# Retention attention: scores of 16 heads in two rounds over four row groups and four banks, with values, state and gate in other PSUM banks

### What does this kernel compute?

```python
q = h @ q_w
k = h @ k_w * scaling
v = h @ v_w
g = h @ g_w
qr = theta_shift(q, sin, cos)
kr = theta_shift(k, sin, cos)
qk = jnp.einsum('bhsd,bhtd->bhst', qr, kr) * mask      # decay for i >= j, else 0
denom = jnp.clip(jnp.abs(jnp.sum(qk, axis=-1, keepdims=True)), 1.0, None)
qk = qk / denom
o = jnp.einsum('bhst,bhtd->bhsd', qk, v_h)
o = rms(o)
o = jax.nn.silu(g) * o
o = o @ out_w
x = residual + o
```

### What does the change do?

The two loops over halves of the heads become two rounds, one for each tile of 128 tokens. A round makes the scores of all 16 heads, with the row group g (which 32 partitions of qT and kT) as the inner loop, and each row group writes a bank of its own, two in `xps` and two in `yps`. Four masks follow each round, and one semaphore count stands for a round. `scm` grows to 16 heads. All values come behind both rounds, those of the first half into `yps`, those of the second into `xps`. State products move to the banks of the q and k projections, the value projection of tile 1 and both gate projections get banks of their own, and the waits follow. The moving operand of a values matmul has 132 columns where it had 128: two heads of 33, each followed by 33 zeros. ScalarE copies the values of both tiles ahead of the two gates.

```diff
--- before.py
+++ after.py
@@ -32,7 +32,7 @@
 DH = D // H
 HG = P // DH
 HALF = H // 2
-VW = P
+VW = 2
 F = 2048
 NE = 16
 TOPK = 4
@@ -71,7 +71,7 @@
 
         NW = 5
         whl = sb("attn_w_halves", [P, 2, NW, KC, D], F32R)
-        scm = sb("scores_masked_sb", [P, HALF, 2 * P])
+        scm = sb("scores_masked_sb", [P, H, 2 * P])
         causal = sb("causal", [P, P])
         turns = [[sb(f"{n}_{t}", [P, ST, D]) for t in ("cos", "sin")] for n in ("q", "k")]
         rnw = sb("retn_w", [P, KC])
@@ -87,7 +87,7 @@
 
         wraw = [scm[:, :, :].rearrange("p h n -> p (h n)")[:, 0:KC * D].rearrange("p (k n) -> p k n", k=KC),
                 qk[:, :, :, :].rearrange("p w s d -> p (w s) d")]
-        v = sb("v_and_ones", [P, ST, H, VW])
+        v = sb("v_and_ones", [P, ST * H + 1, VW, DH + 1])
         gate = sb("gate_rows", [P, ST, D])
         o = sb("o_and_denom", [P, ST, H, DH + 1])
         on = sb("o_normed", [P, ST, D])
@@ -175,8 +175,9 @@
             def _(pool):
                 pool.memset(mhalf[:, :], -0.5).then_inc(half_set, 1)
                 pool.memset(eps[:, :], EPS).then_inc(half_set, 1)
-                pool.memset(v[:, :, :, DH + 1:VW], 0.0).then_inc(ones_set, 1)
-                pool.memset(v[:, :, :, DH:DH + 1], 1.0).then_inc(ones_set, 1)
+                pool.memset(v[:, :, 1, :], 0.0).then_inc(ones_set, 1)
+                pool.memset(v[:, ST * H:ST * H + 1, 0, :], 0.0).then_inc(ones_set, 1)
+                pool.memset(v[:, 0:ST * H, 0, DH:DH + 1], 1.0).then_inc(ones_set, 1)
                 pool.memset(state[:, :, :], 0.0).then_inc(zeros_set, 1)
                 pool.wait_ge(half_set, 2)
 
@@ -270,13 +271,14 @@
                     u = 4 * (ST * b + st)
                     act.wait_ge(proj_up, u + 3)
                     act.wait_ge(o_up, ST * b)
-                    act.activation(v[:, st, :, 0:DH], pps[:, 2, :].rearrange("p (h d) -> p h d", h=H),
+                    act.activation(v[:, st * H:(st + 1) * H, 0, 0:DH],
+                                   pps[:, 2 + st, :].rearrange("p (h d) -> p h d", h=H),
                                    ACT.Copy).then_inc(v_copied, 1)
 
                 def gate_out(b, st):
                     act.wait_ge(proj_up, 4 * (ST * b + st) + 4)
                     act.wait_ge(on_gated, b)
-                    act.activation(gate[:, st, :], pps[:, 3, :], ACT.Silu).then_inc(g_made, 1)
+                    act.activation(gate[:, st, :], yps[:, st, :], ACT.Silu).then_inc(g_made, 1)
 
                 def turn(b, more):
                     for u in range(2 * ST):
@@ -293,19 +295,19 @@
                             part = slice(g * (DH + 1), (g + 1) * (DH + 1))
                             last = act.activation(
                                 state[r, 2 * x:2 * x + 2, part],
-                                xps[r, x, 0:2 * HG * (DH + 1)].rearrange("p (k n) -> p k n", k=2)[:, :, part],
+                                pps[r, x, 0:2 * HG * (DH + 1)].rearrange("p (k n) -> p k n", k=2)[:, :, part],
                                 ACT.Copy)
                     last.then_inc(state_copied, 1)
                     if more:
                         hT_halves(b + 1, 0)
                         hT_halves(b + 1, 1)
-                    for half in range(2):
+                    for half, ps in enumerate((yps, xps)):
                         act.wait_ge(o_up, 2 * b + half + 1)
                         act.wait_ge(on_gated, b)
                         for st in range(ST):
                             last = act.activation(
                                 o[:, st, :, :].rearrange("p (k g) d -> p k g d", k=KC)[:, :, 2 * half:2 * half + 2, :],
-                                yps[:, st, 0:HALF * (DH + 1)].rearrange("p (k g d) -> p k g d", k=KC, g=2),
+                                ps[:, st, 0:HALF * (DH + 1)].rearrange("p (k g d) -> p k g d", k=KC, g=2),
                                 ACT.Copy)
                         last.then_inc(o_copied, 1)
                     act.wait_ge(o_copied, 2 * b + 2)
@@ -315,8 +317,8 @@
                                    ACT.Square).then_inc(o_squared, 1)
                     if more:
                         values_out(b + 1, 0)
+                        values_out(b + 1, 1)
                         gate_out(b + 1, 0)
-                        values_out(b + 1, 1)
                         gate_out(b + 1, 1)
                     for st in range(ST):
                         act.wait_ge(oT_up, ST * b + st + 1)
@@ -329,7 +331,7 @@
                 hT_halves(0, 1)
                 weight_first(2)
                 weight_first(3)
-                act.wait_ge(ones_set, 2)
+                act.wait_ge(ones_set, 3)
                 values_out(0, 0)
                 gate_out(0, 0)
                 weight_first(4)
@@ -382,15 +384,16 @@
                         last = dve.tensor_tensor(swap[:, :, t], pair[:, :, 1 - t], sign[:, :, t], ALU.mult)
                     last.then_inc(rot_read, 1)
 
-                def masks(b, half, first=0, end=HALF // 2):
-                    for q in range(first, end):
-                        dve.wait_ge(scores_up, HALF * b + half * HALF // 2 + q + 1)
-                        if q == 0:
-                            dve.wait_ge(o_up, 2 * b + half)
-                        dve.tensor_tensor(scm[:, 2 * q:2 * q + 2, :].rearrange("p h (s t) -> p (h s) t", s=ST),
-                                          xps[:, q % 2, :].rearrange("p (s t) -> p s t", t=P),
-                                          bcast(causal[:, :].rearrange("p (o t) -> p o t", o=1), [P, 2 * ST, P]),
-                                          ALU.mult).then_inc(scores_masked, 1)
+                def masks(b, st):
+                    dve.wait_ge(scores_up, ST * b + st + 1)
+                    if st == 0:
+                        dve.wait_ge(o_up, 2 * b)
+                    for g in range(HG):
+                        last = dve.tensor_tensor(scm[:, KC * g:KC * (g + 1), st * P:(st + 1) * P],
+                                                 (xps, yps)[g // 2][:, g % 2, :].rearrange("p (k t) -> p k t", k=KC),
+                                                 bcast(causal[:, :].rearrange("p (o t) -> p o t", o=1), [P, KC, P]),
+                                                 ALU.mult)
+                    last.then_inc(scores_masked, 1)
 
                 def norm(b):
                     aa, ms, t, u = (sm[:, k, :, :] for k in range(1, 5))
@@ -442,15 +445,14 @@
                         ln_rows(b + 1)
                     if not (isinstance(b, int) and b == 0):
                         out_rows(b - 1)
-                    masks(b, 0, 0, HALF // 4)
                     if more:
                         hT_rest(b + 1, 0)
-                    masks(b, 0, HALF // 4)
+                    masks(b, 0)
                     if more:
                         hT_rest(b + 1, 1)
-                        rotate(b + 1, 0, 0)
                     masks(b, 1)
                     if more:
+                        rotate(b + 1, 0, 0)
                         rotate(b + 1, 0, 1)
                     norm(b)
                     normed(b)
@@ -505,25 +507,27 @@
             def _(pe):
                 def hT_turn(b, st):
                     pe.wait_ge(h_made, b + 1)
-                    pe.wait_ge((v_copied, g_made)[st], ST * b)
+                    pe.wait_ge(v_copied, ST * b)
                     for k in range(KC):
                         last = pe.transpose(pps[:, 2 + st, k * P:(k + 1) * P], h[:, st, k * P:(k + 1) * P],
                                             ident[:, :])
                     last.then_inc(hT_up, 1)
 
                 def project(b, st, w):
+                    first = isinstance(b, int) and b == 0
                     if w == 0:
                         pe.wait_ge(hT_lo, ST * b + st + 1)
+                        if st == 0 and not first:
+                            pe.wait_ge(state_copied, b)
                     if w < 2:
-                        n = 2 * ST * b + 2 * st + w
-                        if not (isinstance(n, int) and n < 2):
-                            pe.wait_ge(rot_read, n - 1)
-                    else:
-                        pe.wait_ge(v_copied if w == 2 else g_made, ST * b + st)
-                        pe.wait_ge(hT_lo, ST * b + w - 1)
+                        if st or not first:
+                            pe.wait_ge(rot_read, 2 * ST * b + 2 * st + w - 1)
+                    elif w == 3 and not first:
+                        pe.wait_ge(o_copied, 2 * b - 1)
+                    bank = (pps[:, 0, :], pps[:, 1, :], pps[:, 2 + st, :], yps[:, st, :])[w]
                     for n, (i, j) in enumerate(PASSES):
                         for k in range(KC):
-                            last = pe.matmul(pps[:, w, :], hT[:, i, st, k, :], whl[:, j, w, k, :],
+                            last = pe.matmul(bank, hT[:, i, st, k, :], whl[:, j, w, k, :],
```

(66 more changed lines are left out.)

### Where does the old version spend its time?

How to read it: one execution, slowest core, us unless ns; L and a number is a source line. 1 busy time by engine, 2 the same in 40 slices (tenths; PEclk the granted TensorE clock), 3 DMA queues, 4 the chain that set the end, 5 groups by cost and what they waited for, 6 DMA issues and landing times. The chain is left out here.

```text
span 1653.5 us, 23064 instructions
## 1 busy us (share of the span) xinstructions
PE 1402.8 (85%) x8114; PEld 1216.3 (74%) x8114; DVE 973.9 (59%) x1432; ACT 638.0 (39%) x990; POOL 733.4 (44%) x589
## 2 busy tenths in 40 slices
PE   5999999999947999999999235958999999999930
PEld 4888888888845887878887234848999899988930
DVE  5333434333325666988989876426666666665657
ACT  4222112212115544555454113215666656655610
POOL 2133213321224444434452105745777777777710
PEclk9899999999968999999999556978999999999975
DMA  5000000000012332333331105717777777777768
GB/s 207 13 14 13 0 13 13 13 0 0 0 34 81 110 109 95 102 116 115 115 127 64 38 26 144 44 38 248 265 271 277 262 264 260 278 257 247 275 246 305
DMA packets 64184, 210.80 MB, mean 127 GB/s; under 512 B 10038, under 2 KB 10610, under 8 KB 57220
## 3 DMA queue, kind: packets, MB, share of 16 engines
q0 software_dynamic: 30656, 123.31, 21.6%
q1 hardware_dynamic: 33476, 86.80, 16.7%
HBM read 176.97 MB, written 33.11 MB: 127 GB/s over the span
## 5 line engine op out<-in xcount | busy, mean ns | idle before, releaser
L1984 PE MATMUL m_g_ps<-m_xT_halves_sb,m_w_halves_sb 128*128 128x256 f32 x2640 | 334.9, 287 | 1.3 <-DVE m_w_halves_sb L1780 0.9
L1984 PEld LDWEIGHTS m_g_ps<-m_xT_halves_sb,m_w_halves_sb 128*128 128x128 f32 x2640 | 325.3, 195 | 2.2 <-issue 2.0
L526 PE MATMUL proj_ps<-attn_w_halves_sb,hT_halves_sb 128*128 128x512 f32 x768 | 206.0, 430 | 1.4 <-DVE hT_halves_sb L368 1.4
L526 PEld LDWEIGHTS proj_ps<-attn_w_halves_sb,hT_halves_sb 128*128 128x128 f32 x768 | 156.6, 207 | 43.5 <-ACT gate_rows_sb L279 2.3
L1364 PE MATMUL k_g_ps<-cols_halves,k_w_halves_sb 128*128 128x512 f32 x768 | 184.0, 396 | 4.5 <-DVE k_hidden_halves_sb L1251 3.1
L1376 PE MATMUL k_d_ps<-k_w_halves_sb,k_hidden_halves_sb 128*128 128x512 f32 x768 | 185.6, 395 | 0.0
L1364 PEld LDWEIGHTS k_g_ps<-cols_halves,k_w_halves_sb 128*128 128x128 f32 x768 | 145.2, 191 | 35.9 <-issue 4.1
L1376 PEld LDWEIGHTS k_d_ps<-k_w_halves_sb,k_hidden_halves_sb 128*128 128x128 f32 x768 | 142.9, 189 | 31.5 <-issue 2.9
L2000 PE MATMUL m_d_ps<-m_w_halves_sb,m_hidden_halves_sb 128*128 128x512 f32 x660 | 162.6, 396 | 0.0
L1780 DVE TENSOR_TENSOR m_w_halves_sb<-m_w_raw_sb,m_w_halves_sb 128x2048 fp32r<-128x2048 f32 x49 | 112.4, 2293 | 77.8 <-ACT m_w_halves_sb L1713 77.8
L217 POOL TENSOR_TENSOR qk_rows_sb<-rot_cos_sb,rot_sin_sb 128x512 f32<-128x512 f32 x32 | 40.8, 1275 | 256.0 <-DVE rot_sin_sb L382 256.0
(11 more groups left out here) (210 smaller groups left out, 2238.3 us busy)
## 6 DMA issues: line engine op xcount, KB each, us to landing
k_w_raw_sb<-ffn_w SPq DMA_DIRECT2D x64, 512.0 KB, 3.4
m_y_of_tile_sb<-expert_rows SPq DMA_DIRECT2D x16, 1024.0 KB, 7.6
xin_sb<-x SPq DMA_DIRECT2D x8, 512.0 KB, 3.3
k_x_sb<-x SPq DMA_DIRECT2D x8, 512.0 KB, 4.2
k_vT_sb<-ctx SPq DMA_DIRECT2D x8, 512.0 KB, 3.5
xn_rows<-k_xn_rows_of_batch_sb SPq DMA_DIRECT2D x8, 512.0 KB, 3.0
m_x_rows_sb<-xn_rows SPq DMA_DIRECT2D x8, 512.0 KB, 9.6
out<-acc SPq DMA_DIRECT2D x16, 256.0 KB, 7.2
```

Source lines behind the costliest of these rows:

```text
L526: last = pe.matmul(pps[:, w, :], hT[:, i, st, k, :], whl[:, j, w, k, :], start=(n == 0 and k == 0), stop=(n == 2 and k == KC - 1))
L1984: last = pe.matmul(gps[:, g.par, part, c, :], w1h[:, g.par, i, w:w + P], xh[:, g.par, j, k, :], start=(m == 0 and k == 0), stop=(m == 2 an ...
```

### How fast was the old version?

| what | value |
|---|---|
| median of three runs | 1641.49 us (1636.83 to 1647.52) |
| the profiled execution: its time, its span | 1655.28 us, 1653.5 us |
| TensorE busy in the span | 1402.8 us, 85% |
| VectorE, ScalarE, GpSimd busy | 59%, 39%, 44% |
| mean granted TensorE clock | 0.904 of full speed |
| one turn of the attention, by the start of the q transposes | 55.1 us |
| TensorE busy from 266 to 321 us, one turn | 53.56 of 55 us |
| granted clock, 40 to 140, 140 to 240, 240 to 440 us | 0.88, 0.93, 0.96 |

### What did the forecast say?

TensorE was taken to bound the attention stage, busy 53 to 54 of 55 us per batch. Waits 1.1 plus overlap 2 us gave 3.1 per turn, 22 us in seven turns, less about 2 in the last: 1620 us, range 1590 to 1642.

### Did it help?

Faster: a run takes 4.1% less time than it did.

The kernel takes 1575.23 us (median of four runs, 1572.26 to 1581.90) where the kernel before takes 1644.51 in the same comparison: ratio 0.9589, 95% interval 0.9539 to 0.9640, 69 us less. The profiled executions have spans of 1572.6 and 1653.5 us. Their difference of 81 us is larger than that of the medians; the trace of before is one of its longer executions.

What follows compares the result with a forecast made beforehand.

Steps and rivals of the forecast that it cites:

- the overlap: Scores in successive row groups: loads of different groups run side by side, put at 2 us per turn, between 0 and 5.3.
- the clock: Attention turns: only in the opposing case, TensorE losing more to a halved clock, 2 to 3 us per turn, 1660 us; slower 0.09.
- the pitch of 0.11 us: Scores on TensorE: weight loads set the spacing of instructions, 0.11 us each, so 32 need 3.6 us.
- The waits: Attention turn: fewer TensorE waits for state and masks, less the new mask wait, give back 1.1 us per turn.
- The state's wait of 0.78 us: State products, per batch: the wait for the copy that empties their bank goes away, 0.78 us saved.
- mask waits: Calls of scores: 4.07 us with waits for masks against 3.6 without, twice 0.5 us given back per turn.
- The masks that end behind the projection: After each round: four masks of 0.69 us outlast the projection of about 2.6 us, 0.6 us lost per turn.
- the last turn: Final attention turn: no projections to hide two rounds of masks, about 2 us net lost.

### Why was the prediction wrong?

The main cause of the measured gain is that successive scores matmuls sit in four different groups of 32 rows of the array and run at the same time. This acts in two ways: it shortens them, and they no longer pull TensorE's clock down. With the same banks and order but all scores in one row group the kernel took 1643.9 us, 0.9991 of before; with four groups it takes 1575.2. Whether the clock is kept because the stretch is short or because all four groups are in use within it, no run tells apart; with the groups one after the other, in rounds of 2.72 us, it fell behind one round of fourteen.

The sum goes by two kernels between before and after that make every scores matmul over all 128 rows (each then adds up four heads, so only their times count) and keep a clock of 1.00 in the first seven turns: the kernel before over 128 rows 27 us less than before (1642.9 to 1615.8), nearly all of it the clock; the new structure over 128 rows, in which nothing overlaps, 2 us less than that (1614.1); the overlap 39 us less (1575.2). In the seven turns these steps are 30.0, 8.1 and 33.0 of the 71.1 us. The parts belong to one cause, since without overlap the new structure loses the clock as well.

Two steps of the prediction failed: the overlap was sized at less than half, and the clock had no term. Point by point:

- The overlap was put at 2 us per turn, between 0 and a bound of 5.3 us. It is 4.9 by the rounds, 1.10 us against 3.57 us where every score uses all rows and nothing can overlap, and 4.7 by the turns. This term was mis-sized, a middle value between two outcomes; the chip gave nearly the bound. The Trainium skill, "TensorE: Matmul & The Clock Gate", section "Part 3: Packing small matmuls", says that weight loads overlap with running matmuls where the row group differs, and gives 3.07 times for four tiles of 32 rows and 512 columns. By that rule, the trace agrees: 3.73 us for a round in one row group and 1.10 us in four, 3.4 times, with 128 columns in fp32.
- That the pitch of 0.11 us is set by the weight loads was read rightly as far as it goes: the loads of products with 66, 128 and 132 columns follow each other at it. What it doesn't say is whether loads of different row groups go side by side. They do: four per 0.11 us.
- The clock was missing from the sum; it stood only among the dangers, as something that might get worse. It was in the profile of before: 0.93 over the seven turns, and in the turn at 212 us a first call of scores of 5.24 us with a projection of 5.03 us right behind it, where the next projection took 3.06:

```profile
221.99 5.24 PE L561 MATMUL x_ps<-q_cols_sb,k_cols_sb 32*128 32x128 f32 x32
...
227.16 5.03 PE L526 MATMUL proj_ps<-attn_w_halves_sb,hT_halves_sb 128*128 128x512 f32 x12
...
240.59 3.06 PE L526 MATMUL proj_ps<-attn_w_halves_sb,hT_halves_sb 128*128 128x512 f32 x12
```

  This step failed outright: some 27 us were there to be given back, and the change that shortens the scores gave them back (1.00 in the turns after).
- The waits were put at 1.1 us per turn less. The kernel before and the new structure, both with scores over 128 rows and at full clock, need 355.6 and 347.5 us for seven turns, 1.2 us per turn. The total held, partly by luck, for its parts were off and cancelled. The state's wait of 0.78 us is gone, but the waits for copies and for GpSimd's rotation ahead of it grew, so TensorE's idle time there fell by 0.5 us (1.37 to 0.84). A call of scores was to give back 0.5 us of mask waits, twice; at full clock it took 4.00 us against 3.73 for a round in one row group, which is 0.3. The masks that end behind the projection were to cost 0.6 us and cost 0.1: the projection takes 2.9 us from start to start, and the 2.6 that was read is the busy time of its weight loads.
- In the last turn, where no projection covers the masks, 2 us were to be lost. Between the two kernels over 128 rows this turn, from the last of its state copies to the end of the last output projection, went from 45.5 to 55.6 us, so this term was 10 us and not 2. TensorE waits 2.6 us before the second round, 2.6 before the values and 0.9 for the output rows that now share the banks, where before it waited 0.8 twice; and behind the first of these waits the clock falls. The scores of the second half in the kernel before over 128 rows, and the second round in the new structure over 128 rows:

```profile
417.70:421.60 3.90, 3.88 (x34) 3.60 (x32) 2.08 (x3) 0.67 (x2) 0.00 (x0) 1.00 0.02 4
```

```profile
407.10:412.70 5.60, 5.47 (x32) 5.28 (x32) 0.04 (x2) 0.00 (x0) 0.00 (x0) 0.70 0.00 0
```

  In the kernels compared, this loss doesn't show: the last turn of before ran at a lowered clock as well (0.73 over it, 0.72 after), and scores that are shorter by more made it 2.8 us shorter in all. Without the overlap, the 10 us lost here use up the 8.1 us gained in the seven turns.

The wait for the masks in the last turn, from the timeline after:

```profile
371.74 0.58 PE L563 MATMUL x_ps<-q_cols_sb,k_cols_sb 32*128 32x128 f32 x2 [2.59 <-DVE scores_masked_sb_sb L392]
...
376.44 0.81 PE L578 MATMUL y_ps<-v_and_ones_sb,scores_masked_sb_sb 128*128 128x132 f32 x2 [2.60 <-DVE scores_masked_sb_sb L392]
```

### What carries over to other kernels?

Matmuls that contract 32 rows belong in an order in which each one takes another row group than the last, with as many groups in flight as there are: two gave 10 us less of the gain than four here, and even a neighbouring pair at a change of group overlaps. Where the groups wrote into one bank was not tried. Before an estimate is closed, look at the granted clock stretch by stretch: where TensorE is busy and the clock is still below 1.00, the time it costs (here 0.07 of 386 us) is a term of the sum, and what stands right before the drop is the first suspect. A term that can be nothing or nearly its bound should be forecast as two cases, not as their mean. The length of a stretch is read from start to start, since the busy time of its weight loads (2.6 of 2.9 us here) is less. And the turn that has nothing to cover its waits wants a sum of its own: between the two kernels without overlap it lost 10 us, part of it to the clock behind the waits.

### What did the runs show of the hardware that was not expected?

- A busy engine can lose its clock by what it is busy with. The kernel before, with TensorE at work for all of 288.6 to 296.9 us, fell to 0.58 behind 4 us of serial 32-row scores. The same instructions over 128 rows, 3.7 us long, held 1.00 and made the kernel 27 us faster; in the new structure the exchange was worth 30 us. In the two kernels with serial 32-row scores the clock fell during or behind 19 of 28 calls, in the two over 128 rows behind none of 28. More work for the array made the kernel faster.
- A scores matmul over 32 rows and one over 128 rows take the same time by themselves: 3.73 us (all in one row group) and 3.57 us for 32 instructions. The Trainium skill, "TensorE: Matmul & The Clock Gate", section "Why this matters for your kernels", says that a single matmul of 32 rows takes as long as one of 128. The trace agrees within 5% on the single instruction, and the clock behind it comes on top.
- The overlap needs no strict rotation: with the groups one after the other a round took 2.72 us, not 3.6, because products at each change of group ran together.
